# Gathers in five steps from unit 11, results tile by tile, and D's share of x on ScalarE from unit 11 on

## What was changed

The gathers begin in unit 11 in place of unit 12. They are issued for 2, 2, 2, 1 and 1 tiles in units 11 to 15 (4, 4, 4, 2 and 2 gathers) in place of 2 tiles in each of units 12 to 15. VectorE makes a tile's result in the first unit behind its gather in which the tile is also combined, in place of always two tiles in the unit behind their gather. From unit 11 on, xD is made on ScalarE, as eight multiplications of 128x64 by a scalar for each partition, in place of one tensor_tensor of 128x512 on GpSimd.

```diff
-GATHER_AT = 12
-GATHERS = 2
+SKIP_ACT = 11
+GATHER_AT = 11
+GATHERS = (2, 2, 2, 1, 1)
...
 def gathers_at(u):
-    return OUT_TILES[GATHERS * (u - GATHER_AT):GATHERS * (u - GATHER_AT + 1)] if u >= GATHER_AT else []
+    z = u - GATHER_AT
+    return OUT_TILES[sum(GATHERS[:z]):sum(GATHERS[:z + 1])] if z >= 0 else []
+
+
+def results_at(u):
+    step = lambda n, t: max(HALF_U + 2 + n, next(s for s in range(NU) if t in gathers_at(s)) + 1)
+    return [t for n, t in enumerate(OUT_TILES) if step(n, t) == u]
...
+                    def skip_x(u):
+                        d, k = UNITS[u][0], u % 2
+                        act.wait_ge(xD_ready, u)
+                        act.wait_ge(sum_ready, u - 1)
+                        done1(act, "tr", u)
+                        for b in range(B):
+                            for h in range(MH):
+                                r = slice(h * HD, (h + 1) * HD)
+                                m = act.activation(xD[:, k, b, r], xtok[:, k, b, r], ACT.Copy, scale=dskip2[:, d, b, h:h + 1])
+                        m.then_inc(xD_ready, 1)
...
                             tokens(u + 1)
+                            if u + 1 >= SKIP_ACT:
+                                skip_x(u + 1)
...
-                    def gather(t):
+                    def gather(t, z):
...
-                                                    ).then_inc(rows_back[OUT_TILES.index(t) // GATHERS], 16)
+                                                    ).then_inc(rows_back[z], 16)
...
                         gated(u)
-                        if u + 1 < NU:
+                        if u + 1 < min(NU, SKIP_ACT):
                             skip_x(u + 1)
...
                         for t in gathers_at(u):
-                            gather(t)
+                            gather(t, u - GATHER_AT)
...
                     def result(t):
                         done1(dve, "s", t)
-                        z = OUT_TILES.index(t) // GATHERS
-                        dve.wait_ge(rows_back[z], 16 * B * len(OUT_TILES[GATHERS * z:GATHERS * (z + 1)]))
+                        z = next(z for z in range(len(GATHERS)) if t in gathers_at(GATHER_AT + z))
+                        dve.wait_ge(rows_back[z], 16 * B * GATHERS[z])
...
-                        for t in gathers_at(u - 1):
+                        for t in results_at(u):
                             result(t)
-                    for t in out_at(NU) + out_at(NU + 1):
-                        combined(t)
-                    for t in gathers_at(NU - 1):
-                        result(t)
+                    for u in range(NU, NU + 2):
+                        for t in out_at(u):
+                            combined(t)
+                        for t in results_at(u):
+                            result(t)
```

More of the change, by code:

```diff
@@ L1445, in build @@
             w1_loaded = [sem(f"w1_loaded{z}") for z in range(WS1)]
-            rows_back = [sem(f"rows_back{z}") for z in range(-(-NT // GATHERS))]
+            rows_back = [sem(f"rows_back{z}") for z in range(len(GATHERS))]
             xr_loaded = [sem(f"xr_loaded{z}") for z in range(2)]
```

## The program it belongs to

```python
def _mamba2(x, ...):                      # once forward, once on the flipped x
    z, xBC, dt = split(x @ in_w.T)
    xBC = silu(_dconv(xBC, conv_w, conv_b))
    xh, Bm, Cm = split(xBC)               # xh: 4 heads of 64
    y = _ssd(dt, A, xh, Bm, Cm) + Dp[None, None, :, None] * xh
    y = y.reshape(Bsz, L, D_INNER) * silu(z)
    y = y * rsqrt(mean(y * y, -1) + EPS) * norm_w
    return y @ out_w.T

s = mamba2(xn, forward) + flip(mamba2(flip(xn), backward))
g = silu(layer_norm(expert_of_token(xn) + xn))
x = x + s * g                             # x is (2, 1024, 128), float32
```

## Where the time went without the edit

| what | before |
|---|---|
| median of 3 runs | 679.42 us (678.75 to 680.98) |
| the profiled execution | 678.28 us, span 676.5 us |
| TensorE busy | 619.1 us, 92% |
| VectorE busy | 428.9 us, 63% |
| ScalarE busy | 329.5 us, 49% |
| GpSimd busy | 276.9 us, 41% |
| ScalarE's copy to Btok, 128x128 (L1778) | 0.27 to 0.31 us |
| ScalarE idle ahead of L1742 for units 13, 14 and 15 | 4.36, 4.31 and 4.36 us |

### One profiled run, no edit

How to read it: one execution, slowest core, us unless ns; L and a number is a source line. 1 busy time by engine, 2 the same in 40 slices (tenths; PEclk the granted TensorE clock), 3 DMA queues, 4 the chain that set the end, 5 groups by cost and what they waited for, 6 DMA issues and landing times. The chain is left out here.

```text
span 676.5 us, 15941 instructions
## 1 busy us (share of the span) xinstructions
PE 619.1 (92%) x6020; PEld 500.9 (74%) x6020; DVE 428.9 (63%) x1159; ACT 329.5 (49%) x794; POOL 276.9 (41%) x298
## 2 busy tenths in 40 slices
PE   4997999999999999999999999776999999999854
PEld 2546997469999548999845988664788888878744
DVE  6279950664432275443059867659688888899963
ACT  3563334754343664444575352144776966844320
POOL 3000288501011001011044463456485685886883
PEclk9899999999999999999999999966999999999987
DMA  8930241205677003675013010021512201000111
GB/s 262 302 91 1 59 164 44 70 1 148 199 217 221 1 1 93 215 208 160 13 32 122 18 33 16 2 59 47 158 30 82 80 23 38 17 13 2 36 43 48
DMA packets 49035, 57.04 MB, mean 84 GB/s; under 512 B 5824, under 2 KB 38592, under 8 KB 48960
## 3 DMA queue, kind: packets, MB, share of 16 engines
q1 hardware_dynamic: 45888, 49.73, 24.6%
q0 software_dynamic: 3072, 6.30, 3.1%
HBM read 41.26 MB, written 14.75 MB: 83 GB/s over the span
## 5 line engine op out<-in xcount | busy, mean ns | idle before, releaser
L1026 POOL TENSOR_TENSOR og_g<-o_g,gate 128x512 f32<-128x512 f32 x32 | 40.7, 1272 | 256.2 <-DVE o_g L1209 143.3
L894 ACT ACTIVATE hT<-bank,we 128x128 f32<-128x128 f32 x156 | 45.1, 386 | 77.5 <-PE bank L765 77.5
L656 PE MATMUL bank<-xT,wqkv 128*128 128x512 f32 x128 | 62.7, 613 | 0.0
L1314 DVE TENSOR_SCALAR ebuf<-ebuf 128x512 f32<-128x512 f32 x64 | 28.2, 441 | 53.5 <-ACT ebuf L954 53.5
L1224 DVE TENSOR_TENSOR obuf<-bank,we 128x128 f32<-128x128 f32 x39 | 11.2, 287 | 72.3 <-PE bank L775 72.3
L1178 DVE TENSOR_TENSOR sm<-bank,causal 128x512 f32<-128x512 f32 x64 | 41.1, 683 | 17.7 <-PE bank L674 17.7
L954 ACT ACTIVATE ebuf<-bank 128x512 f32<-128x512 f32 x64 | 38.0, 598 | 25.6 <-PE bank L656 22.2
L985 POOL DMA_INDIRECT xn<-eo_sorted,posi x32 | 31.9, 997 | 30.3 <-DMA eo_sorted<-obuf 21.4
L775 PE MATMUL bank<-we,hT 128*128 128x128 f32 x312 | 43.3, 282 | 0.0
L765 PE MATMUL bank<-xTr_all,we 128*128 128x128 f32 x312 | 41.2, 275 | 0.0
L656 PEld LDWEIGHTS bank<-xT,wqkv 128*128 128x128 f32 x128 | 23.2, 193 | 23.3 <-issue 22.6
(11 more groups left out here) (322 smaller groups left out, 1551.3 us busy)
## 6 DMA issues: line engine op xcount, KB each, us to landing
we<-in_we SPq DMA_DIRECT2D x39, 578.0 KB, 4.0
w<-in_we SPq DMA_DIRECT2D x19, 258.0 KB, 3.1
xs_sorted<-zero_t SPq DMA_DIRECT2D x1, 4096.0 KB, 27.1
xs_sorted<-zero_t SPq DMA_DIRECT2D x1, 2496.0 KB, 13.6
eo_sorted<-obuf SPq DMA_DIRECT2D x39, 64.0 KB, 3.8
xTr_all<-xs_sorted SPq DMA_DIRECT2D x9, 256.0 KB, 3.9
wqkv<-in_w_qkv SPq DMA_DIRECT2D x2, 768.0 KB, 8.4
xr<-xs_sorted SPq DMA_DIRECT2D x19, 64.0 KB, 1.8
```

Source lines behind the costliest of these rows:

```text
L656: filled0(pe.matmul(o[:, :], wqkv[:, c:c + P], xT[:, g, :], start=True, stop=True), "qk", g, j)
L894: m = act.activation(hT[:, t % 2, i, :], psum0("eh", t)[:, i * P:(i + 1) * P], ACT.Gelu, bias=bias[:, i:i + 1])
L1026: pool.tensor_tensor(og_g[:, :, :], o_g[:, :, :], gate[:, :, p * P:(p + 1) * P], ALU.mult).then_inc(og_ready, 1)
```

## Timing with the edit

Faster: a run takes 0.99% less time than it did.

The changed kernel takes 672.16 us (median of 5 runs, 671.82 to 675.11) against 679.42 us before, measured beside it. The ratio is 0.9901 with a 95% interval of 0.988 to 0.9923, so it is faster by 5.2 to 8.2 us.

A forecast was written before the change was run, and what follows sets the result against it. TensorE was taken to set the pace up to about 632 us, then GpSimd without a pause; 679.4 us less 6.8 for GpSimd's list and one result less, plus 0.6 for VectorE's delay, gave 673.2 us, range 670.8 to 676.2.

The forecast's parts named there:

- The main cause: GpSimd ahead of the last roots: two gathers fewer in units 14 and 15, 2.4 us each, and x's share, 1.2 us.
- The four gathers that went into unit 11: GpSimd ahead of unit 13's xdt: they meet 3.0 us idle time; xdt about 1 us later, still ahead of its use.
- the time that it leaves free on GpSimd's list: Unit 15 on GpSimd: x's share by D leaves the engine ahead of the last roots, worth 1.2 us.
- The step that was wrong: Behind VectorE's results in units 12 and 13: the next convolution, and TensorE's turn of x, start about 0.6 us later.
- the pairs in units 12 and 13: VectorE's results: about 3.3 us expected in unit 12 and 2 us in unit 13, where a pair took 3.83 us.
- one result less at the end: Behind the last combination: one result in place of two, which take 1.66 us, so a gain of 0.8 us.
- the slower way: Units 12, 13, 15: VectorE delays 7.7 us, ScalarE 2.4 us, giving 682.7 us; slower by over 0.3% had chance 0.03.
- ScalarE's eight multiplications: On ScalarE: at most 2.4 us a unit, fitting its idle time of some 4.3 us; the slower case adds 2.4 us.

## Review

### Why the prediction was right, and where a term was off

The prediction was 673.2 us with a range of 670.8 to 676.2; the kernel took 672.16 us, against 679.42 before. In the traces, counted from the first product of unit 12, in which the first effects show, to the end of the span, the gain is 6.0 us (60.0 to 54.0), near the 6.2 us that the prediction added up. The medians lie 7.3 us apart; the rest is smaller than the spread of executions of one kernel (677.25 to 682.44 us in 25 of the kernel before), and nothing in the traces stands for it.

**The main cause.** In the last two units GpSimd works through one list, and the last roots (the factors of the norm), the last product and the end hang on it. The change takes four gathers and one share of x by D out of the part of this list between unit 15's xdt (x scaled by dt, with which GpSimd opens that unit's work) and the last roots. That part took 19.98 us before and 13.79 us after, 6.2 us less; the prediction had 6.0. With the gathers alone it took 14.78 us, with the share alone 18.91 us, so the gathers are worth 5.2 us of it and the share 1.1. The four gathers that went into unit 11 filled 3.0 us of GpSimd's idle time and delayed no product of TensorE there, as forecast. They did push GpSimd's gate in unit 12 (the two passes that add x's share by D and multiply by silu(z)) back by 1.2 us, into VectorE's new results.

**The parts by themselves.** With the new gathers and results and D's share left on GpSimd the kernel took 676.68 us (ratio 0.9955 to the kernel before), with D's share moved alone 677.77 us (0.9974), with both 672.16 us (0.9901). In the traces, from unit 12's first product to the end of the span, the gains are 3.0, 2.1 and 6.0 us. The two parts help each other: with the share still on GpSimd the gathers of unit 11 end later and VectorE's results in unit 12 take 4.37 us in place of 3.84. TensorE then stops for 2.34 us in place of 1.55, and its next product takes 3.78 us in place of 2.79. More than half of what the share is worth comes this way, from GpSimd and VectorE standing less in each other's way ahead of unit 15 (1.5 of 2.1 us alone, 1.9 of 2.9 us beside the gathers); the smaller part is the time that it leaves free on GpSimd's list, for which the prediction had 1.2 us.

**The step that was wrong.** The prediction said that from some 632 us on GpSimd works without a pause, and let VectorE's new results in unit 12 delay unit 15's work by 0.6 us. But GpSimd's list did have a pause ahead of unit 15's xdt, 0.89 us before and 2.14 us after, in which it waited for ScalarE's xtok, and this came late because VectorE's convolution did. So VectorE's delay counted there in full: from unit 12's first product, the convolution and with it unit 15's xdt came 1.3 us later than before. The sizes of the passes were forecast well: the pairs in units 12 and 13 took 3.84 and 1.59 us, 5.4 together, where 3.3 and 2 were expected, in place of one pair of 3.83. What failed is that only 0.6 of these 1.5 us would come through. The idle time of VectorE ahead of unit 13's pair, which could have taken up the rest, was 0.85 us before (0.27 and 0.58), and it was still 0.89 us after, in one wait for TensorE, which had itself stopped for 1.55 us behind the late convolution. The lower clock that followed this stop (0.64 of full speed on average) is not the reason: in the kernel with two gathers put from unit 14 into unit 15 the same product ran at the full clock, and xdt still came 1.1 us later than before. With all results kept back until unit 15 the stop was gone, xdt came 3.8 us earlier and the kernel took 669.46 us. So the early results were the cause of that delay; against that kernel the changed one gave back there, with 3.8 us, more than half of the 5.2 us that its gathers won.

**The terms that were missing.** The last product, 16 matmuls, took 2.03 us in place of 3.52. TensorE's pause ahead of it fell from 2.83 to 0.67 us, and the granted clock of the product was 1.00, the 2.4 GHz level. With two gathers moved from unit 14 into unit 15 this pause was 4.64 us, the clock 0.50, the 1.2 GHz level, the product 3.76 us and the kernel 674.70 us. Of TensorE the Trainium skill says, in "TensorE: Matmul & The Clock Gate", section "What's actually happening", that a gate passes all or half of its clock by how busy the engine has recently been; the two levels in this trace agree.

The second missing term is GpSimd's drain, with which it closes its list. It took back about half of what the faster product and the one result less gained at the end. It begins with the second of the last roots and took 8.68 us in every kernel here, and no span ended less than 8.9 us behind that instruction. Before, the stores ended the span 9.95 us behind it. In the changed kernel, as in the two others whose last product ran at the full clock, the drain ended it 8.9 us behind, with the stores done 1.3 us sooner. At the lower clock, one result less at the end is worth about the 0.8 us that the prediction gave it (10.4 us with D's share moved alone and two results there, 9.5 us with two gathers moved into unit 15 and one result). With the faster product beside it, both together bring 1.1 us and not 2.2.

**The sum as measured**, from unit 12's first product to the end of the span: -6.2 us on GpSimd's list, +1.3 us for the later xdt, and -1.1 us behind the last roots give -6.0 us, as the traces show. Against the prediction's -6.0, +0.6 and -0.8, the one large error, 0.7 us too little against, is mostly made up by 0.2 and 0.3 us too little in favour, the last of them by a path that was not foreseen. That the total came nearer than this term is luck.

**Why the slower way did not come.** It needed VectorE's delay to pass through in full from units 12 and 13, 7.7 us, and ScalarE's eight multiplications to stand in unit 15's way with 2.4 us. The multiplications took 2.02 us a unit, ran in ScalarE's idle time behind its copies, and nothing waited for them; of VectorE's delay 1.3 us arrived, because the pair in unit 13, no longer beside GpSimd's gate, took 2.2 us less than before.

### What to carry to other kernels

When one engine's list sets the end, count what stands in it between the last input and the last output; work moved out of that part gains its full time, while the same work costs little in an earlier unit where the engine is idle. Look next at what the moved work allows to start earlier on other engines: here VectorE's results, made as soon as their data was there, held up the convolutions that feed the next units, and the same results made in the idle time near the end were better: 669.46 against 672.16 us, 2.7 us by the medians, with ratios of 0.9865 and 0.9901 to the kernel before whose intervals overlap, and 3.7 us in the traces from unit 12 on. Price TensorE's last products by the pause ahead of them, not by a product in the middle of the kernel. And look at what ends the span before pricing anything at the end: here the span could not end before GpSimd's drain, which ended it 8.9 us behind the start of GpSimd's last instruction. The kernel before took 9.95 us there, so that the faster last product and the result less, 2.2 us together, brought only 1.1 us.

### What the runs showed of the hardware

- A VectorE pass with both inputs in SBUF (128x256, float32) takes 0.42 us alone; the two that ran in full beside GpSimd's gate in unit 12 took 1.37 and 1.49 us. The gate works on 128x512 with 1.27 us a pass and took up to 1.45 us then. The combination, which reads its first operand from PSUM, took 0.42 us both with GpSimd idle and beside it. The Trainium skill, "SBUF — State Buffer", section "Who interferes with whom", says that a VectorE instruction with two SBUF inputs contends with a GpSimd instruction that reads SBUF, and that the ports which the two share are an exclusive lock; the trace agrees, the extra 0.95 to 1.07 us being a little less than one GpSimd pass.
- TensorE's last product, the same 16 matmuls in every kernel, takes 2.03 us behind pauses of 0.67, 0.73 and 1.01 us, and 3.52 to 3.76 us behind pauses of 2.82, 2.83 and 4.64 us. The same 16 matmuls earlier in the last units took 2.03 us behind pauses of 1.46 us (the kernel before) and 1.66 us (D's share left on GpSimd), and 2.78 us behind one of 1.97 us (the kernel before). In unit 13 a pause of about 1.55 us was followed by a lower clock in the changed kernel (the product there took 2.79 us) and by the full one in the kernel with two gathers moved from unit 14 into unit 15 (2.02 us), so that one pause of this length went both ways.
- Eight ScalarE multiplications of 128x64 by a scalar for each partition took 2.02 us together, 0.25 us each, about twice the time of the one GpSimd pass of 128x512 (1.04 to 1.23 us) that they replace. They were still the better choice (672.16 us against 676.68 with the share left on GpSimd), since ScalarE had stood idle for some 4.3 us in each of units 13 to 15 and GpSimd's list was full behind unit 15's xdt.
- GpSimd's drain at the end of the kernel took 8.68 us in all six kernels (8.678 to 8.685), from the start of GpSimd's last instruction, whether two or four gathers stood just ahead of it. Where the stores were done sooner, the span ended 8.9 us behind that instruction. What makes it this long stays open.
